# Decoder kernel: fourth norm and its products by pairs, and the expert layer's bias products on 112 lines

**Profiler page.** How to read it: one execution, slowest core, us unless ns; L and a number is a source line. 1 busy time by engine, 2 the same in 40 slices (tenths; PEclk the granted TensorE clock), 3 DMA queues, 4 the chain that set the end, 5 groups by cost and what they waited for, 6 DMA issues and landing times.

```text
span 703.8 us, 8157 instructions
## 1 busy us (share of the span) xinstructions
PE 486.6 (69%) x2364; PEld 360.0 (51%) x2364; DVE 416.1 (59%) x1329; ACT 227.2 (32%) x640; POOL 201.6 (29%) x289
## 2 busy tenths in 40 slices
PE   6979991500000477389999983979999886769980
PEld 6965471400000466336666663857677454658870
DVE  5067768999899964704322226577774245844463
ACT  2366810300001014011221102078885444235520
POOL 5013330300000303043453224244441502055444
PEclk8999996755555578559999995999999999669995
DMA  5301021393000386121021013033005200125723
GB/s 160 114 2 31 11 32 36 53 134 69 8 0 9 124 300 170 36 60 45 23 81 47 24 40 102 1 106 91 1 1 151 75 1 0 53 83 165 144 87 114
DMA packets 48775, 48.98 MB, mean 70 GB/s; under 512 B 14673, under 2 KB 41877, under 8 KB 48509
## 3 DMA queue, kind: packets, MB, share of 16 engines
q1 hardware_dynamic: 40972, 33.34, 16.8%
q0 software_dynamic: 7760, 15.14, 9.4%
HBM read 36.11 MB, written 9.31 MB: 65 GB/s over the span
## 4 chain that ended last, share of the span: by engine, by line
PE 49%; DVE 30%; issue 5%; DMA 4%; ACT 4%; POOL 4%; SPq 4%; POOLq 0%; DVEq 0%; ACTq 0%
PE ps L1113 41%; PE ps L1116 8%; DVE big L1696 7%; DVE mtmp L1691 3%; SPq L551 2%; POOL big L844 2%; DVE rk L1981 1%; DVE rk L1980 1%; DVE big L1988 1%; DVE big L1737 1%; DVE big L1738 1%; SPq L547 1%; ACT big L862 1%; DVE big L1752 1%; DVE big L1782 1%
## 5 line engine op out<-in xcount | busy, mean ns | idle before, releaser
L1113 PE MATMUL ps<-big,ctxT_r 128*128 x368 | 118.4, 455 | 0.0
L862 ACT ACTIVATE big<-ps 112x448 f32<-112x448 f32 (+4 forms) x82 | 49.2, 620 | 112.3 <-PE ps L1113 60.9
L1113 PEld LDWEIGHTS ps<-big,ctxT_r 128*128 128x128 f32 x368 | 66.4, 196 | 24.3 <-issue 16.6
L1113 PE MATMUL ps<-ones,esel 8*112 8x1 f32 x2 | 0.5, 330 | 104.5 <-DVE esel L1761 104.5
L1116 PEld LDWEIGHTS ps<-ident,big 112*112 112x112 f32 (+5 forms) x401 | 47.3, 148 | 45.6 <-DVE big L1988 17.0
L1116 PE MATMUL ps<-ident,big 112*112 112x112 f32 (+5 forms) x401 | 60.0, 278 | 15.2 <-DVE big L1988 5.0
L1696 DVE TENSOR_TENSOR_SCAN big<-mtmp,big 32x47 f32<-32x47 f32 x248 | 62.5, 287 | 11.7 <-DMA big<-Vc_r 11.7
L1113 PE MATMUL ps<-big 112*128 112x112 f32 (+4 forms) x370 | 66.2, 325 | 1.6 <-issue 0.7
L862 ACT ACTIVATE ctxT_r<-ps 128x256 f32<-128x256 f32 (+3 forms) x74 | 31.0, 432 | 79.7 <-PE ps L1116 71.2
L1113 PEld LDWEIGHTS ps<-ones,esel 8*112 8x112 f32 x2 | 0.4, 279 | 104.9 <-DVE esel L1761 104.9
L1946 DVE COPY ctxT_r<-ps 128x512 f32<-128x512 f32 x21 | 14.5, 692 | 55.4 <-PE ps L1116 54.9
(11 more groups left out here) (271 smaller groups left out, 1015.6 us busy)
## 6 DMA issues: line engine op xcount, KB each, us to landing
big<-in_L_ffn_W SPq DMA_DIRECT2D x16, 512.0 KB, 7.0
routed<-Vc_r SPq DMA_DIRECT2D x29, 128.0 KB, 2.1
big<-in_ctx SPq DMA_DIRECT2D x4, 750.0 KB
ctxT_r<-in_ctx POOLq DMA_DIRECT2D x4, 750.0 KB, 20.9
big<-in_L_ffn_Wg SPq DMA_DIRECT2D x16, 128.0 KB, 2.5
big<-in_L_ffn_Wu SPq DMA_DIRECT2D x16, 128.0 KB, 2.4
big<-in_L_ffn_Wd SPq DMA_DIRECT2D x16, 128.0 KB, 2.5
normed<-N_r SPq DMA_DIRECT2D x2, 896.0 KB, 5.1
```

The costliest lines, as they stand in the source:

```text
L862: return nc.scalar.activation(dst, src, func, **kw).then_inc(free[act], 1)
L1113: return nc.tensor.matmul(dst, lhsT, rhs, start=first, stop=last)
```

**Timings so far.**

| what | value |
|---|---|
| time, median of 3 runs | 706.15 us (704.35 to 706.63) |
| profiled execution | 705.76 us, span 703.8 us |
| busy: PE, DVE, ACT, POOL | 486.6, 416.1, 227.2, 201.6 us |
| chain that ended last, by engine | PE 49%, DVE 30%, issue 5%, DMA 4%, ACT 4%, POOL 4%, SP's queue 4% |
| granted clock, mean | 0.829 |
| loop of the first expert layer | 301.9 to 418 us |
| last scatter issued, first `Yg0` load issued | 418.50 us, 420.99 us |
| query, key and value products | 441.01 to 458.01 us |
| first transposes of the heads | 458.53 us |
| POOL's addition of the output bias (line 786) | 440.75 us, 4.62 long |
| POOL's first masked key (line 812) | 464.41 us |

**Computes.**

```python
# layer 0, experts: E=8, two picked per token, H=256, D=512
h = relu(einsum('bsh,ehd->bsed', x, W1) + b1)
y = einsum('bsed,edh->bseh', h, W2) + b2
out = einsum('bseh,bse->bsh', y, cw)      # cw: weight of a picked expert, else 0
x = x + out
# layer 1, self-attention
x = _layernorm(x)
xq = x @ wq.T + bq ; xk = x @ wk.T + bk ; xv = x @ wv.T + bv
```

**Modification.**

`BR` becomes T = 112, so the two operands of the bias product get lines 40 to 111; `eid` gets a third fill, numbers from 64 up for lines 64 to 111, and the lines that hold no bias are zero. In each accumulation the bias product now comes last. 20 dummy matmuls in two places become 40 behind the loop. The norm is turned by pairs of batches (`pair_turn`, one bank a pair) with a reader of its own, `parted`; each pair's four product slots follow its turn. `Yg0` holds the pairs in reversed order, so that `QKV` overlaps the pair that is combined first. DVE's order is written out.

```diff
-        BR = 40
+        BR = T
-        WARM = ((20, 0), (0, 0), (0, 0), (8, 12), (0, 0), (6, 2))
+        WARM = ((20, 0), (0, 0), (0, 0), (40, 0), (0, 0), (6, 2))
-        ln_slots[3] = ring.take(*[dve] * 4)
-        r_qkv = ring.take(*[dve] * (2 * B))
+        turn3, r_qkv = {}, []
+        for q4 in range(B // 2):
+            (turn3[q4],) = ring.take(parted)
+            r_qkv += ring.take(*[dve] * 4)
...
-                    sp.dma_start(Yg0[:, k, 2 * i:2 * i + 2], rows[:, 2 * i:2 * i + 2]).then_inc(yg0_loaded[i], 16)
+                    sp.dma_start(Yg0[:, k, B - 2 - 2 * i:B - 2 * i], rows[:, 2 * i:2 * i + 2]).then_inc(yg0_loaded[i], 16)
...
-            nc.gpsimd.iota(eid[32:BR], pattern=[[0, 1]], base=0, channel_multiplier=1,
+            link(nc.gpsimd.iota(eid[32:64], pattern=[[0, 1]], base=0, channel_multiplier=1,
+                                allow_small_or_imprecise_dtypes=True))
+            nc.gpsimd.iota(eid[64:BR], pattern=[[0, 1]], base=64, channel_multiplier=1,
...
-            ln_scale(3)
-            ln_hi(3, NTs3)
+            for q4 in range(B // 2):
+                ln_scale(3, (q4,))
+                sc.wait_ge(full, turn3[q4].n + 1)
+                nc.scalar.activation(NTs3[0][:, :, 2 * q4 * T:(2 * q4 + 2) * T],
+                                     bank(turn3[q4])[:, 0:HT].rearrange("p (k n) -> p k n", k=KD), ACT.Copy)\
+                    .then_inc(s["norm_hi_ready"], 1)
...
-                return mm(dst, bass.AP(te.tensor, te.offset + m, [te.ap[0], [0, 128]]), bias0_s[:, lo_:lo_ + width], True, False)
+                return mm(dst, bass.AP(te.tensor, te.offset + m, [te.ap[0], [0, 128]]), bias0_s[:, lo_:lo_ + width], False, True)
...
-                    expert_bias(dst, m, 0, F0)
                     wait_act(r_xt0[m])
                     for k in range(KD):
-                        last = mm(dst, XT0[:, m % 3, k, :], expert_w(m, k * F0, F0), False, k == KD - 1)
-                    filled(last)
+                        mm(dst, XT0[:, m % 3, k, :], expert_w(m, k * F0, F0), k == 0, False)
+                    filled(expert_bias(dst, m, 0, F0))
...
-                    expert_bias(dst, m, F0, D)
                     wait_dve(r_ht0[m])
                     for j in range(M0):
-                        last = mm(dst, hT0[:, m % 2, j, :], expert_w(m, KD * F0 + j * D, D), False, j == M0 - 1)
-                    filled(last)
-            ln_turn(3)
-
-            pe.wait_ge(s["wt_lo_ready"], 1)
+                        mm(dst, hT0[:, m % 2, j, :], expert_w(m, KD * F0 + j * D, D), j == 0, False)
+                    filled(expert_bias(dst, m, F0, D))
+            keep_warm(turn3[0], WARM[3][0])
+
             for i, slot in enumerate(r_qkv):
                 b = i // 2
+                if i % 4 == 0:
+                    pair_turn(turn3[b // 2], 3, b // 2)
+                    pe.wait_ge(free[parted], turn3[b // 2].count)
+                    pe.wait_ge(s["wt_lo_ready"], 1)
                 cols = slice(0, 2 * D) if i % 2 == 0 else slice(2 * D, 3 * D)
-                wait_dve(ln_slots[3][KD * (b // HB) + KD - 1])
...
-            for i in range(B // 2):
+            def combine0(i):
                 ve.wait_ge(yg0_loaded[i], 16 * PICKS)
...
+            def pair_lo3(q4):
+                cols = slice(2 * q4 * T, (2 * q4 + 2) * T)
+                src = bank(turn3[q4])[:, 0:HT].rearrange("p (k n) -> p k n", k=KD)
+                ve.wait_ge(s["norm_hi_ready"], 2 * KD + q4 + 1)
+                v.tensor_tensor(NTs3[1][:, :, cols], src, NTs3[0][:, :, cols], ALU.subtract).then_inc(free[parted], 1)
...
+            combine0(0)
+            combine0(1)
+            pair_lo3(0)
+            combine0(2)
+            pair_lo3(1)
+            qkv_added(0)
+            qkv_added(1)
+            combine0(3)
+            pair_lo3(2)
+            qkv_added(2)
+            qkv_added(3)
+            pair_lo3(3)
+            for b in range(4, B):
+                qkv_added(b)
```

More of the change, by code:

```diff
@@ L343, in decoder_kernel @@
         ring = BankRing()
-        act, dve, routing = "act", "dve", "routing"
+        act, dve, routing, parted = "act", "dve", "routing", "parted"
         ln_slots = {}
@@ L460, in decoder_kernel @@
         free = {act: sem("banks_emptied_by_act"), dve: sem("banks_emptied_by_dve"),
-                routing: sem("routing_banks_emptied")}
+                routing: sem("routing_banks_emptied"), parted: sem("row_banks_emptied")}
         names = ("ident_ready", "consts_ready", "x_loaded0", "x_loaded1", "w0_loaded", "qkv_w_hi_ready",
@@ L1916, in _ @@
             ve.wait_ge(s["bias0_hi_ready"], 1)
-            v.tensor_tensor(bias0_s[32:BR], bias0[32:BR], bias0_s[32:BR], ALU.subtract).then_inc(s["bias0_ready"], 1)
+            v.tensor_tensor(bias0_s[32:64], bias0[32:64], bias0_s[32:64], ALU.subtract).then_inc(s["bias0_ready"], 1)
             route(0, E0, NT0, WN0, rt0, r_rank0, r_src0, token_id0)
@@ L1959, in _ @@
                     for b in (2 * i, 2 * i + 1):
-                        v.scalar_tensor_tensor(X[:, b, :], Yg0[:, k, b], top_p[:, k, b:b + 1], X[:, b, :],
+                        v.scalar_tensor_tensor(X[:, b, :], Yg0[:, k, B - 2 - 2 * i + b % 2], top_p[:, k, b:b + 1], X[:, b, :],
                                                ALU.mult, ALU.add).then_inc(s["combined0"], 1)
@@ L1963, in _, with qkv_added @@
                 ln_step(3, i, lambda b: None)
[L1964 to L1972, removed]
+            def pair_lo3(q4):
[3 more added lines that the diff above has]
+                v.tensor_tensor(NTs3[1][:, :, cols], src, NTs3[0][:, :, cols], ALU.subtract).then_inc(free[parted], 1)
+            def qkv_added(b):
+                for i, slot in ((2 * b, r_qkv[2 * b]), (2 * b + 1, r_qkv[2 * b + 1])):
+                    w0_, w1_ = (0, 2) if i % 2 == 0 else (2, 3)
+                    cut = dict(w=w1_ - w0_, c=NH)
+                    empty(slot, v.tensor_tensor(
+                        QKV[:, w0_:w1_, :, b, :],
+                        bank(slot)[0:T, 0:(w1_ - w0_) * D].rearrange("p (w c d) -> p w c d", **cut),
+                        big[0:T, o_bq + w0_ * D:o_bq + w1_ * D].rearrange("p (w c d) -> p w c d", **cut), ALU.add))
+            combine0(0)
[12 more added lines that the diff above has]
+                qkv_added(b)
             for i, slot in enumerate(r_hT):
```

**Predicted.** TensorE was taken to bound the first expert layer's loop without a pause, 5.23 us a tile, with time lost at the bias products. From 705.8 us, -16.4 for the loop and +1.1 behind it gave 690.5, range 686.5 to 696.5.

**After the run.** Faster: a run takes 2.4% less time than it did.

The changed kernel takes 688.01 us (median of 4, 687.51 to 690.97) against 706.39 us before: ratio 0.9763, 95% interval 0.9728 to 0.9798. The profiled execution spans 686.0 us instead of 703.8. The forecast was 690.5.

A forecast was written before the change was run, and what follows sets the result against it.

The forecast's parts named there:

- The loop: First expert layer's 21 tiles: bias products on 112 lines lose their pauses, 0.76 us a tile; -16.4 us, bounds 16.0 and 16.8.
- Bias last: Bias product closing each accumulation in the expert loop: same records in another order, 0 us.
- Can others keep the pace: Other engines and queues in the expert loop at 4.45 us a tile: 0, at most 1.5 us once.
- Norm by pairs: Fourth norm and products behind the loop: -1.5 us at full clock, +2.6 for the low clock at pair 0.
- the clock's term: Products of pair 0 behind the loop: low clock expected after PE's idleness, +2.6 us, 3.4 if all low.
- Rival A: Pair 0 behind the loop: the clock holds or is back at once, without the 2.6 us; 687.9 us, chance 0.15.
- DVE's stall at the parts of pair 0: DVE waits about 1.6 us at pair 0's low part before combining pair 2; called hidden behind 4.25 us of products.
- POOL's addition: Added bias of the output, 4.6 us on POOL, moves to about 451, before the masked keys at 464: hidden.
- What was called untouched: Everything after the transposes of heads: said not to be touched by the change.
- B: Rival for the expert loop: part of the pauses stays, half of 16.4 us; 698.7 us, chance 0.08.
- C: Rival: another queue becomes the bound at 4.45 us a tile, or longer pair hand-overs; 692.5 to 696 us, chance 0.08.
- D: Rival for the loop: pauses belong to bias products as such and stay in full; 706.9 us, up to 708, chance 0.07.

The follow-up runs named there:

- lines alone: The kernel before with 112 lines instead of 40 in the bias products and nothing else (bias still first, norm by halves): 688.32 us, ratio 0.9750.
- order alone: The kernel before with the bias product last instead of first, 40 lines, nothing else: 702.77 us, ratio 0.9947.
- 64 and 72 lines: The changed kernel with 64 or 72 lines in the bias products instead of 112, one execution of each: 704.09 us and 690.12 us.

**Why the prediction was right.**

**The loop, -16.4 us expected.** The tile went from 5.23 to 4.46, 0.77 a tile, 21 x 0.77 = 16.2. The step from rows 4 and 5 to all 42 bias products held, and the run with lines alone shows it by itself. The two bounds that were given, 16.0 and 16.8, enclose it. That the pause goes when the lines go up is what the forecast rested on.

**Low clock at the loop's start, not in the sum.** The loop is 20.0 us shorter, 3.8 more than the tiles. The clock rose at 305.22 us instead of 313.52; by the factor of 1.8 in rows 10, an estimate, 8.3 us at the low clock do what 4.6 do at the high one, so 3.7 us of it are the clock. This term was missing. It is more than the whole 2.5 us between forecast and result: alone it would have put the time at 686.7, at the edge of the range, and another missing term, +1.8 us below, took half of it back. That the forecast came so near is in this part luck. What delays the rise in the kernel before isn't shown: two profiles of it have the same delay, lines alone and order alone each shorten it, but the first of these by less than the change did, and with one profile of each that is no proof.

**Bias last: 0 expected.** Right at 112 lines (688.10 first, 688.01 last), wrong at 40, where it gives 0.09 us a tile, and in its one profile the clock rose 4.9 us behind the first transposes instead of 11.6.

**Can others keep the pace: 0 expected.** No wait stands in TensorE's loop. DVE waited for a scatter behind the long POOL instruction, 2.56 us before the copy at 341.67 where 1.22 are usual, and that stayed covered.

**Norm by pairs, -1.5 + 2.6 = +1.1 expected.** The products started 2.5 us behind the normalising (2.3 expected), the changes of pair cost 1.9 us each (starts 6.2 us apart, less 4.25 for the products; 2.05 expected), and pair 0 took 6.45 us, at the low clock up to 417.8, 2.0 more than at the high one (2.6 expected). From the normalising to the heads it was 27.98 against 27.43, +0.5. Sign and mechanism were right, the clock's term 0.6 too large. Rival A, that the clock holds, was wrong; with 55 dummies instead of 40 it does hold. DVE's stall at the parts of pair 0 was hidden, as was POOL's addition, which began at 430.48, 14 us before the masked keys at 444.77.

**What was called untouched, was not quite.** From the heads to the end it took 1.8 us more. Up to the end of the attention's exponentials 1.1 us of it are there already (77.8 against 76.7 us behind the first transposes of heads). In the changed kernel an extra low stretch starts 13 us behind them:

```profile
449.00:451.90 2.90, 0.73 (x2) 0.00 (x0) 2.80 (x6) 2.78 (x17) 2.64 (x5) 1.00 0.75 225
452.00:455.40 3.40, 3.18 (x11) 2.21 (x12) 2.20 (x6) 2.81 (x15) 0.60 (x1) 0.50 0.80 239
455.50:460.00 4.50, 4.20 (x29) 3.02 (x29) 3.55 (x11) 3.98 (x20) 1.19 (x2) 1.00 0.83 237
```

In the kernel before the same place was as thinly used and the clock stayed:

```profile
469.00:472.00 3.00, 0.51 (x2) 0.14 (x2) 2.93 (x6) 2.88 (x17) 2.27 (x5) 1.00 0.87 259
472.00:475.40 3.40, 2.92 (x16) 1.45 (x16) 3.26 (x9) 3.37 (x20) 1.57 (x2) 1.00 0.79 241
```

Of the fourteen profiles, the eight with that low stretch take 77.5 to 77.9 us to the end of the exponentials and the six without it 76.7. So about 1 us can be lost or won behind a change's own place; what decides whether the stretch comes isn't shown. The other 0.7 us lie behind the second expert layer's loop: POOL's sixteen gathers take 19.4 us instead of 18.9, and the last of them lands after 3.21 us instead of 2.72. The second profile of the kernel before has 3.00 there, so this part may be no more than the spread between executions.

Of the rivals, B (part of the pauses stays), C (another queue becomes the bound) and D (nothing changes in the loop) did not come true; against D speak the run with lines alone and those with 64 and 72 lines most plainly. Sum of the terms as measured: -16.2 - 3.8 - 0.2 + 0.5 + 1.8 = -17.9, and the span is 17.8 shorter.

**What to carry to other kernels.**

When a chain is one engine without a wait, compare its instructions' distances with those of the same instructions elsewhere in the trace: what a dense loop of the same kinds pays per record is the price, and the rest has a cause that a row of loads can name. A small matmul whose contraction has 40 or 64 lines, between full ones, costs 0.34 to 0.39 us beyond its own work here; padded with zero lines to 72 or 112 it costs TensorE nothing extra. Dummies that ended 4.5 us before the work changed nothing, and those that ended 1.3 us before it kept the clock. A dependent chain across engines was hidden here by starting it one unit of work ahead (20.6 us from the normalising to the end of the products), not by splitting the unit (27.5 against 26.9 before).

**What the runs showed of the hardware that was not expected.**

The pause of a narrow matmul depends on its place: 0.77 us a tile when the bias on 40 lines opened the accumulation, behind transposes (5.23 against 4.46), and 0.68 when it closed it, behind products (5.14 against 4.46). In the changed kernel TensorE stood still for 4.5 us behind its dummies, and the granted clock was 1.00 until the end of that (407.60 to 411.00) and 0.50 behind it; with 55 dummies the 2.2 us from 410.00 to 412.20, with four transposes in them, left it at 1.00.
